# GNN layer on one core: the second to last output pair moved into the last turn, the last quad taken tile by tile, one fill moved to other engines

**Profiler page.** How to read it: one execution, slowest core, us unless ns; L and a number is a source line. 1 busy time by engine, 2 the same in 40 slices (tenths; PEclk the granted TensorE clock), 3 DMA queues, 4 the chain that set the end, 5 groups by cost and what they waited for, 6 DMA issues and landing times.

```text
span 2021.1 us, 45477 instructions
## 1 busy us (share of the span) xinstructions
PE 1728.7 (86%) x10471; PEld 1564.2 (77%) x10471; DVE 936.4 (46%) x2131; ACT 584.7 (29%) x1027; POOL 1510.4 (75%) x1598
## 2 busy tenths in 40 slices
PE   7789788898898898898898898898898888888897
PEld 6678777787787787787787787787787787777786
DVE  6454444444444354454454444444444444444443
ACT  6522222233232232232232232232222222222221
POOL 7677777777777777777777777777777777777775
PEclk9889998899999899998999999999999999999999
DMA  9755555555555555555555555555555555555553
GB/s 300 243 160 170 154 171 168 169 155 169 175 164 171 164 175 170 167 173 169 165 174 170 165 174 170 165 166 178 164 165 180 164 164 177 166 166 169 166 181 117
DMA packets 132890, 348.14 MB, mean 172 GB/s; under 512 B 33483, under 2 KB 51150, under 8 KB 132686
## 3 DMA queue, kind: packets, MB, share of 16 engines
q0 software_dynamic: 76224, 208.24, 34.9%
q1 hardware_dynamic: 50206, 132.09, 20.0%
q10 hardware_dynamic: 6256, 6.03, 0.9%
HBM read 333.41 MB, written 12.82 MB: 171 GB/s over the span
## 4 chain that ended last, share of the span: by engine, by line
SPq 29%; PE 23%; issue 19%; DMA 13%; POOL 11%; DVE 3%; DVEq 1%; ACT 0%; POOLq 0%; ACTq 0%
SPq L285 19%; POOL gathered L360 11%; PE ps_E L856 10%; PE ps_A L870 9%; DMA e_sb<-in_edge 7%; SPq L281 6%; DMA gathered<-node_table,src_stage 4%; SPq L273 2%; DVE msg L647 1%; PE ps_B L897 1%; DMA x_ring<-in_x 1%; PE ps_E L830 1%; DVEq L651 1%; SPq L301 0%; DMA x_ring<-in_src_hand 0%
## 5 line engine op out<-in xcount | busy, mean ns | idle before, releaser
L360 POOL DMA_INDIRECT gathered<-node_table,src_stage x1538 | 1459.5, 949 | 477.6 <-issue 419.1
L856 PE MATMUL ps_E<-we_sb,e_sb 128*128 128x256 f32 x3224 | 926.1, 412 | 230.7 <-DMA e_sb<-in_edge 217.7
L870 PEld LDWEIGHTS ps_A<-sel,msg 128*128 128x128 f32 x6448 | 895.9, 202 | 112.3 <-issue 52.1
L870 PE MATMUL ps_A<-sel,msg 128*128 128x80 f32 x6448 | 871.8, 281 | 42.8 <-DVE msg L647 40.5
L432 ACT COPY ps_E<-bias 128x512 f32<-128x512 f32 x802 | 472.9, 590 | 1383.3 <-DVE msg L647 1356.9
L856 PEld LDWEIGHTS ps_E<-we_sb,e_sb 128*128 128x128 f32 x3224 | 587.9, 202 | 303.6 <-issue 193.5
L647 DVE TENSOR_TENSOR msg<-ps_E,gathered 128x512 f32<-128x512 f32 x757 | 518.0, 684 | 386.4 <-DMA gathered<-node_table,src_stage 237.9
L656 DVE TENSOR_TENSOR aggT<-aggT,ps_A 128x160 f32 x403 | 129.6, 322 | 575.5 <-PE ps_A L870 544.9
L616 DVE TENSOR_TENSOR sel<-ps_I,rel 128x320 f32<-128x320 f32 x403 | 193.7, 481 | 50.0 <-issue 45.6
L347 POOL DMA_INDIRECT raw<-in_x,src_early x50 | 47.4, 949 | 15.1 <-issue 15.1
L897 PE MATMUL ps_B<-wn_sb,hT_sb 128*128 128x256 f32 x200 | 52.9, 411 | 0.0
(11 more groups left out here) (69 smaller groups left out, 271.5 us busy)
## 6 DMA issues: line engine op xcount, KB each, us to landing
e_sb<-in_edge SPq DMA_DIRECT2D x202, 512.0 KB
hand<-node_table SPq DMA_DIRECT2D x3072, 1.0 KB
gathered<-node_table,src_stage POOLq DMA_INDIRECT x1538
x_ring<-in_x SPq DMA_DIRECT2D x12, 512.0 KB, 6.8
node_table<-msg SPq DMA_DIRECT2D x24, 256.0 KB, 5.1
x_ring<-in_x SPq DMA_DIRECT2D x23, 256.0 KB
out<-out_sb ACTq DMA_DIRECT2D x23, 256.0 KB, 2.8
raw<-in_x,src_early POOLq DMA_INDIRECT x50
```

Source lines behind the costliest of these rows:

```text
L360: pool.indirect_dma_start(out=gathered[:, s, j, :], out_offset=None, in_=node_table, in_offset=bass.IndirectOffsetOnAxis(ap=src_stage[:, c ...
L856: last = nc.tensor.matmul(ps_E[j % 4][0:TE, t, :], e_sb[:, (j // 4) % 2, c * TE:(c + 1) * TE], we_sb[:], start=False, stop=True, skip_grou ...
L870: last = nc.tensor.matmul(ps_A[u % 2][:, h, 0:WIN], msg[0:TE, j % 4, t, h * P:(h + 1) * P], sel[0:TE, u % 2, 2 * r + t, :], start=(r == 0 ...
```

**Old kernel.**

| what | value |
|---|---|
| median of 3 runs | 2023.95 us (2022.52 to 2026.24) |
| profiled execution: its own time | 2023.01 us |
| profiled execution: span | 2021.1 us |
| PE busy | 1728.7 us, 86% |
| DVE busy | 936.4 us, 46% |
| ACT busy | 584.7 us, 29% |
| POOL busy | 1510.4 us, 75% |
| granted TensorE clock, mean | 0.932 |

**Task.**

```python
# x (6250, 256), src and dst (206250,), sorted by dst, edge_attr (206250, 128), all float32 / int32
h = relu(layernorm(x))
node_t = h @ W_node + b_node
edge_t = edge_attr @ W_edge + b_edge
messages = node_t[src] * edge_t
aggregated = segment_sum(messages, dst, 6250)
out = x + aggregated @ W_out + b_out
```

**Change tried.** Three things change. First, the second to last output pair (`copy_aT(NBLK)`, an output product after the third sum, `finish_block(NBLK)`, `store_out(NBLK)`) is produced inside the partial turn, and after the last flush only the single tile remains, with its weights read straight from `aggT`. `add_x` now adds the bias in PSUM and then x, in every block, where before `bias_x` added the bias to x ahead of time; the store of the pair is waited for at the end. Second, the last quad's four gathers have a semaphore each; tiles 0 and 1 are multiplied together, tiles 2 and 3 one by one, each with its own four sums. Third, GpSimd's fill of 2048 columns of `aggT` goes: VectorE fills 4096 (3072 before), ScalarE two pieces of 2048 at the start and two of 2560 later (four of 2048 later, before).

```diff
-    ZP, ZD, ZA = 2048, 5120, 2048
+    ZD, ZA, ZB = 4096, 2048, 2560
 # SyncE
             load_edges(IT - 1, 1)
+            sp.wait_ge(out_ready, NBLK - 1)
+            sp.dma_start(x_res, rows_of(x, 2 * EARLY, 2)).then_inc(x_res_loaded, 16)
...
             sp.wait_ge(last_ready, 1)
-            sp.dma_start(rows_of(out, 2 * EARLY, 2), out_sb[:]).then_inc(last_stored, 16)
-            sp.wait_ge(last_ready, 2)
             sp.dma_start(out[N - NTAIL:N, :], msg[0:NTAIL, 0, 0, :]).then_inc(last_stored, 16)
 # GpSimd
-            pool.memset(agg_flat[:, 0:ZP], 0.0).then_inc(agg_zero, 1)
...
             gather(NBLK, 0, 0)
-            gather(NBLK, 0, 1, 4)
+            pool.wait_ge(msg_ready, 32 * NBLK - 2)
+            pool.sem_inc(gather_turn, 1)
+            for t in range(4):
+                pool.indirect_dma_start(out=gathered[:, 1, t, :], out_offset=None, in_=node_table,
+                                        in_offset=bass.IndirectOffsetOnAxis(ap=src_stage[:, 0, 8 + t:9 + t], axis=0)
+                                        ).then_inc(tail_landed[t], 16)
 # ScalarE
+            def zero_sums(at, n):
+                nc.scalar.copy(agg_flat[:, at:at + n], zero_col[:].to_broadcast([P, n])).then_inc(agg_zero, 1)
+            act.wait_ge(zero_set, 1)
+            zero_sums(ZD, ZA)
+            zero_sums(ZD + ZA, ZA)
             deviation(0)
...
-            act.wait_ge(agg_zero, 2)
-            for z in range(4):
-                nc.scalar.copy(agg_flat[:, ZD + z * ZA:ZD + (z + 1) * ZA], agg_flat[:, 0:ZA]).then_inc(agg_zero, 1)
+            for z in range(2):
+                zero_sums(ZD + 2 * ZA + z * ZB, ZB)
...
+            copy_aT(NBLK)
             for j in range(2):
                 seed(IT - 1, j)
+            store_out(NBLK)
...
-            act.wait_ge(last_go, 1)
-            nc.scalar.copy(aT_sb[:].rearrange("p h t n -> p h (t n)"),
-                           aggT[:, :, EARLY * PER:(EARLY + 1) * PER]).then_inc(last_aT, 1)
 # VectorE
-            nc.vector.memset(agg_flat[:, ZP:ZD], 0.0).then_inc(agg_zero, 1)
+            nc.vector.memset(zero_col[:], 0.0).then_inc(zero_set, 1)
+            nc.vector.memset(agg_flat[:, 0:ZD], 0.0).then_inc(agg_zero, 1)
...
-            def add_x(ready, rows=x_res):
-                nc.vector.tensor_tensor(out_sb[:], ps_B[:].rearrange("p (t d) -> p t d", t=2), rows, ALU.add
-                                        ).then_inc(ready, 1)
+            def add_x(total, ready):
+                sums = ps_B[:].rearrange("p (t d) -> p t d", t=2)
+                nc.vector.tensor_tensor(sums, sums, bias2[:, 2, :, :], ALU.add).then_inc(out_biased, 1)
+                dve.wait_ge(out_biased, total)
+                nc.vector.tensor_tensor(out_sb[:], sums, x_res, ALU.add).then_inc(ready, 1)
...
+            def last_half(t):
+                dve.wait_ge(tail_landed[t], 16)
+                nc.vector.tensor_tensor(msg[:, 1, t % 2, :], ps_E[1][:, t % 2, :], gathered[:, 1, t, :], ALU.mult
+                                        ).then_inc(tail_msg, 1)
+
+            def last_quad():
+                k = 4 * (IT - 1) + 2
+                one_hot(IT - 1, 2)
+                dve.wait_ge(seg_done, 2 * k - 3)
+                dve.wait_ge(edge_mm, 2 * k + 1)
+                for t in range(2):
+                    dve.wait_ge(tail_landed[t], 16)
+                nc.vector.tensor_tensor(msg[:, 0, :, :], ps_E[0][:], gathered[:, 1, 0:2, :], ALU.mult).then_inc(msg_ready, 1)
+                flush(IT - 1, 1)
+                finish_block(NBLK)
+                dve.wait_ge(seg_done, 2 * k - 2)
+                dve.wait_ge(edge_mm, 2 * k + 2)
+                last_half(2)
+                last_half(3)
...
                             if turns < 4:
+                                if (u, r) == (0, 0):
+                                    dve.wait_ge(aT_ready, b - 1)
                                 continue
...
-                            if at == (2, 3) and done:
-                                bias_x(b)
...
-            edge_block(NBLK, turns=1)
+            edge_block(NBLK, turns=1, quads=2)
+            last_quad()
             flush(IT - 1, 2)
...
-            nc.vector.tensor_copy(hT_sb[:, 0, 0:H, :], aggT[:, :, NPAIR * PER:NPAIR * PER + P]).then_inc(last_tile_aT, 1)
             dve.wait_ge(last_mm, 1)
-            dve.wait_ge(last_biased, 2)
-            add_x(last_ready, x_last[:, 0:2, :])
-            dve.wait_ge(last_mm, 2)
-            nc.vector.tensor_tensor(msg[:, 0, 0, :], ps_E[0][:, 0, :], x_last[:, 2, :], ALU.add).then_inc(last_ready, 1)
+            nc.vector.tensor_tensor(msg[:, 0, 0, :], ps_E[0][:, 0, :], x_last, ALU.add).then_inc(last_ready, 1)
+            dve.wait_ge(out_stored, 16 * (EARLY + 1))
 # TensorE
-            for j in range(6):
+            for j in range(5):
                 if j < 4:
                     edge_product(IT - 1, j + 2)
                 sum_pair(IT - 1, j)
+                if j == 2:
+                    pe.wait_ge(aT_ready, NBLK - 1)
+                    out_product(ps_B, lambda h, t: aT_sb[:, h, t, :]).then_inc(out_mm, 1)
+            for t in range(2):
+                pe.wait_ge(tail_msg, t + 1)
+                for h in range(H):
+                    last = nc.tensor.matmul(ps_A[0][:, h, 0:WIN], msg[:, 1, t, h * P:(h + 1) * P], sel[:, 0, 2 + t, :],
+                                            start=False, stop=(t == 1), skip_group_check=True)
+            last.then_inc(seg_done, 1)
...
-            pe.wait_ge(last_aT, 1)
-            out_product(ps_B, lambda h, t: aT_sb[:, h, t, :]).then_inc(last_mm, 1)
-            pe.wait_ge(last_tile_aT, 1)
-            out_product(ps_E[0][:].rearrange("p t d -> p (t d)"), lambda h, t: hT_sb[:, 0, h, :], tiles=1
-                        ).then_inc(last_mm, 1)
+            pe.wait_ge(last_go, 1)
+            out_product(ps_E[0][:].rearrange("p t d -> p (t d)"),
+                        lambda h, t: aggT[:, h, (NT - 1) * P:NT * P], tiles=1).then_inc(last_mm, 1)
```

More of the change, by code:

```diff
@@ L39, in gnn_program @@
     NCUT = 256
-    ZP, ZD, ZA = 2048, 5120, 2048
+    ZD, ZA, ZB = 4096, 2048, 2560
     assert GE == TPG * TE and D == 2 * P and NT == 2 * NPAIR + 1 and NQ == 13
     assert IT == 4 * NBLK + 1 and KQ == 4 * (IT - 1) + 3 and G == 2 * IT and NTILE == 16 * IT
-    assert EARLY == NPAIR - 1 and AW >= N + WIN and ZD + 4 * ZA == H * AW and ZA <= ZD
+    assert EARLY == NPAIR - 1 and AW >= N + WIN and ZD + 2 * ZA + 2 * ZB == H * AW
     assert src.shape[1] == 64 * (NBLK + 1) and src_raw.shape[1] == RAW
@@ L63, in gnn_program @@
         x_res = x_ring[:, 0, 0:2, :]
-        x_last = x_ring[:, 1, 0:3, :]
+        x_last = x_ring[:, 1, 0, :]
         raw_h = x_ring[:, 2, 0:2, :]
@@ L98, in gnn_program @@
         eps_root = sb("eps_root", [P, 1])
+        zero_col = sb("zero_col", [P, 1])
         stat = sb("stat", [P, 2, 4, 6])
@@ L176, in gnn_program @@
         out_mm = sem("out_mm")
-        x_biased = sem("x_biased")
+        out_biased = sem("out_biased")
         x_res_loaded = sem("x_res_loaded")
@@ L183, in gnn_program @@
         raw_landed = sem("raw_landed")
+        zero_set = sem("zero_set")
+        tail_landed = [sem(f"tail_landed{t}") for t in range(4)]
+        tail_msg = sem("tail_msg")
         hand_idx_loaded = [sem(f"hand_idx_loaded{z}") for z in range(2)]
@@ L203, in gnn_program @@
         last_go = sem("last_go")
-        last_aT = sem("last_aT")
-        last_tile_aT = sem("last_tile_aT")
         last_mm = sem("last_mm")
@@ L267, in _ @@
             sp.wait_ge(h_ready, NPAIR + 1)
-            sp.dma_start(x_last, rows_of(x, 2 * EARLY, 3)).then_inc(x_last_loaded, 16)
+            sp.dma_start(x_last, x[(NT - 1) * P:NT * P, :]).then_inc(x_last_loaded, 16)
             def load_edges(i, s):
@@ L327, in _ @@
             sp.wait_ge(last_ready, 1)
-            sp.dma_start(rows_of(out, 2 * EARLY, 2), out_sb[:]).then_inc(last_stored, 16)
-            sp.wait_ge(last_ready, 2)
             sp.dma_start(out[N - NTAIL:N, :], msg[0:NTAIL, 0, 0, :]).then_inc(last_stored, 16)
-            sp.wait_ge(last_stored, 32)
+            sp.wait_ge(last_stored, 16)
         @block.gpsimd
@@ L451, in copy_aT @@
             def copy_aT(b):
-                act.wait_ge(flushed, 16 * b + 4)
+                act.wait_ge(flushed, 16 * b + (1 if isinstance(b, int) and b == NBLK else 4))
                 act.wait_ge(out_mm, b - 1)
@@ L495, in _ @@
             redo = act.value_load(redo_flag[0:1, 0:1], min_val=0, max_val=N)
+            copy_aT(NBLK)
             for j in range(2):
                 seed(IT - 1, j)
+            store_out(NBLK)
             with act.If(redo > 0):
-                with act.Fori(0, EARLY) as v:
+                with act.Fori(0, EARLY + 1) as v:
                     act.wait_ge(redo_go, v + 1)
@@ L584, in find_far @@
                 nc.vector.tensor_reduce(farmax[:], far, AX.X, ALU.max).then_inc(farmax_ready, 1)
```

(57 more changed lines are left out.)

**Forecast.** With GpSimd issuing gathers back to back in the last turn, the change was taken to act only on the last 25 us and first 5: 4.2 gained less 1.6, about 2.5 us, giving 2021.5 us, range 2018.9 to 2024.5.

**Outcome.** The edit hardly moved the run time (-0.25%).

The kernel after takes 2017.51 us (median of 11 runs, 2015.42 to 2021.56) against 2023.35 us (11 runs, 2019.44 to 2026.85) for the kernel before, run side by side. The ratio is 0.9975, with a 95% interval of 0.9967 to 0.9983: 5.1 us less, 3.4 to 6.7.

What follows compares the result with a forecast made beforehand.

Steps and rivals of the forecast that it cites:

- Moving the pair's copy and matmuls behind which nothing then waits: After the last flush: ACT copy (0.63 us) and eight matmuls leave, about 1.7 us remains where 5.3 stood; some 4.2 gained.
- The flush 1.6 us later: Last quad: pair's product (1.8 to 2.0 us) delays the fourth sum, two 0.68 us adds precede the last multiplies; flush at 2011.2.
- Nothing counted at the front: Start: GpSimd begins early gathers nearly 2 us sooner, but waits that much longer for the node table's stores; 0 gained.
- The sum held only these terms: Whole kernel: change acts on the last 25 us and first 5; 4.2 less 1.6, about 2.5 us gained.

**Why the prediction was right at the end and wrong in the sum.**

The prediction said 2021.5 us, 2.5 us below the 2023.95 it started from. Measured were 2017.51 us, 5.1 us less by the ratio, and below the range that began at 2018.9. About half of the gain is the one forecast for the end; the other half, about 2.8 us, comes from the bias add in the 23 blocks of the long loop, which no longer lengthens GpSimd's gathers.

- **Moving the pair's copy and matmuls behind which nothing then waits, priced at 4.2 us: right.** From the last flush's end to the end of the span 11.56 us became 7.14, 4.4 less.
- **The flush 1.6 us later, since the pair's product delays the fourth sum and its two adds hold the last multiplies: right in kind and nearly in size.** From the last gather's start to the flush's end 6.57 us became 8.89 in the full kernel (2.3 later), and in a kernel cut to 115 of the 403 quads 6.23 became 7.72 (1.5 later). The two differ by where TensorE stood: it began the pair's product 1.62 us after the last gather's start in the full kernel, 0.47 in the cut one. Net the end took 18.13 and then 16.03 us, and in the cut kernel 18.03 and then 15.44: 2.1 to 2.6 us gained, where 2.5 were forecast. With the last two tiles multiplied at once, the cut kernel's end took 15.94 us: tile by tile is worth about half a microsecond behind the adds.
- **Nothing counted at the front: right within 0.3 us.** The first table gather began 0.31 us sooner (73.05, then 72.74), GpSimd's wait for the table's stores grew from 6.2 to 7.3 us, and with the fills alone changed the cut kernel took 640.98 instead of 641.30 us.
- **The sum held only these terms, and that is the step that failed.** The prediction held that the change acts on the last 25 us and the first 5, and so put the long loop between them at nothing, without a reason. The bias add was priced as 0.68 us of VectorE's time where the last pair is finished; that the same edit changes all 23 earlier blocks was left out. Before, each block added the bias to x with both operands in SBUF. A gather on GpSimd that began during such an add ended no sooner than 0.82 us after it: it took up to 1.35 us instead of 0.95, 2.83 us over the 23 blocks. GpSimd issues gathers back to back, one in 1.25 us, so this went into the time. After, the bias is added to the product in PSUM, and the lengthening is 0. With this one edit made alone in the full kernel, the ratio to the kernel before was 0.9986 (0.9977 to 0.9995), 2.8 us less (1.0 to 4.7).

So the measured 5.1 us are 2.1 to 2.6 at the end, about 2.8 from the bias add in the blocks and 0.3 at the front, 5.2 to 5.7 together, within the interval of 3.4 to 6.7. The cause that was missed is as large as the one that was forecast.

Why the two profiled executions differ by only 1.5 us is seen in the loop: in the one of the kernel after GpSimd stood still for 3.9 us beyond its usual gap of 0.30 at three places where it waited for messages (at 554, 709 and 1855 us), against 2.9 us at two such places before, and its gathers followed each other at 1.252 us instead of 1.250, 2.9 us over 1,537 of them. In the cut kernel with the whole change the spacing is 1.250 us as in the cut kernel before, and it is 1.250 in the full kernel with the bias edit alone, so nothing here ties it to the change; where it comes from stays open.

**What to carry to other kernels.**

Where one engine issues back to back and sets the pace, look at the spread of its own instruction's length in the trace before: a few that are 0.1 to 0.4 us longer than the median, at the same place of every turn, point to another engine's instruction that began just ahead of them. When a diff changes a helper that the loop calls too, price it in the loop as well as at the place for which it was changed. With GpSimd gathering back to back, a VectorE add that can take one operand from PSUM was cheaper here than the same add with both in SBUF, though VectorE's own time is the same.

**What the hardware showed unexpectedly.**

A gather of 128 rows was held when it began during VectorE's add of two SBUF operands, and not when the gather began first. With the add 0.68 us long, gathers that began 0.04, 0.16 and 0.33 us after its start took 1.46, 1.35 and 1.18 us, all ending near 1.5 us after that start; one that began 0.04 us before it took 0.95. That close together either can come first. In the cut kernel before, a gather that began 0.04 us after a compare of two SBUF operands took its usual time, and the compare took 0.71 us, where the same compare took 0.64 in the cut kernel with the whole change:

```profile
136.15 0.71 DVE L579 TENSOR_TENSOR dst_i<-dst_i,rel 128x464 f32<-128x464 f32 x1
...
136.19 0.95 POOL L360 DMA_INDIRECT gathered<-node_table,src_stage  x1 [0.31 <-issue]
```

Two SBUF operands are not the only case. With the fills alone changed, a gather that began 0.18 us into an instruction with a single SBUF input (a tensor-scalar of 464 columns, SBUF to SBUF) was held too, in the one case on record; it ended 0.82 us after that instruction:

```profile
137.13 0.40 DVE L584 TENSOR_SCALAR dst_i<-rel 128x464 f32<-128x464 f32 x1
137.31 1.04 POOL L361 DMA_INDIRECT gathered<-node_table,src_stage  x1 [0.30 <-issue]
```

Gathers that began during the statistics of rows (`BATCH_NORM_STATS2`, also one SBUF input) were not: in the kernel before 11 began at least 0.15 us before its end, and the longest took 0.95 us. What sets the two apart no run here shows.

The hold by two operands is seen, longer, at the start of the edge stage of the kernel before, where VectorE compares two SBUF operands over 1616 columns:

```profile
139.58 1.84 DVE L579 TENSOR_TENSOR dst_i<-dst_i,rel 128x1616 f32<-128x1616 f32 x1
139.97 2.27 POOL L360 DMA_INDIRECT gathered<-node_table,src_stage  x1 [0.30 <-issue]
```

That gather took 2.27 us, and it ended 0.82 us after the compare, as those beside the short adds did after theirs.
